# A four-layer graph stack: the first batch's adjacency, source terms, buffers and weights handled another way

## The edit

For batch 0 only, the adjacency is cast by the DMA straight into SBUF (into `shared`, two halves of 512 columns), TensorE turns it by 64 transposes of bf16 blocks into five PSUM banks, and ScalarE (tiles 1, 3, 4, 5, 7) and VectorE (0, 2, 6) copy the eight tiles into AT. The source terms of layer 0, and of head 0 of layer 1, are spread over 128 partitions by a product with a matrix whose columns are all alike, and read from PSUM; the store and load of the row fall away for layer 0. Layer 0 has eight weight buffers instead of three. The two turnings of x and the three projections write separate PSUM banks. The weights of the later layers are prepared on VectorE right after its last layer-0 unit, not after the normalisation. Their loads are issued right after that of x. The transfer of batch 1's adjacency waits for other events. FIRST_OWN_RAMPS has 6 pairs instead of 10. The tables of steps of all engines are drawn up anew for the sections of the start, of batch 0 and of batch 1 (all but SyncE's tables are left out below; the other sections keep theirs, apart from entries of steps that no longer exist).

```diff
@@ L88 of the kernel before @@
     OWN_RAMPS = (4, 8, 21, 24, 27)
-    FIRST_OWN_RAMPS = (3, 5, 8, 11, 14, 17, 20, 23, 26, 29)
+    FIRST_OWN_RAMPS = (5, 10, 15, 20, 25, 29)
     nc.disable_value_cache = True
@@ L309 of the kernel before @@
-        def ring0(b):
...
-            return weight3[:, 0:P0_RING, :] if b == 1 else weight0
+        first_adj = shared[:].rearrange("p r n -> p (r n)").bitcast(BF16).rearrange("p (t n) -> p t n", t=T)
+        first_ring = [weight0[:, q, :] for q in range(P0_RING)] + [s1row[:, q, :] for q in range(S_RING)] \
+            + [yf[:].rearrange("p t d -> p (t d)"), elu[:].rearrange("p t d -> p (t d)")]
+        spread0 = x2[:, 0, :]
+        spread1 = x2[:, 1, :]
+        ident_bf = x2[:, 2, :].bitcast(BF16)[:, 0:P]
+        BY_SCALAR = (1, 3, 4, 5, 7)
+        BY_VECTOR = (0, 2, 6)
+        SCALAR_COPIES = {1: 1, 2: 3, 4: 4, 5: 5, 7: 7}
+        VECTOR_COPIES = {0: 0, 1: 2, 5: 6}
+        FIRST_BANKS = 5
...
+        def first_bank(jt):
...
+            return kp[:, jt % FIRST_BANKS, :].bitcast(BF16)
...
+        def copied(jt):
...
+            return (at_by_scalar, BY_SCALAR.index(jt) + 1) if jt in BY_SCALAR else (at_by_vector, BY_VECTOR.index(jt) + 1)
...
+        def project0_bank(b, g):
...
+            return kp[:, 2 + g, :] if b == 0 and g else fp[:, 0, :]
...
+        def source_rows(b):
...
+            return s1_rows if b else weight3[0:H1, 3, :]
...
+        def ring0(b, jt):
...
+            if b == 0:
+                return first_ring[jt]
+            return (weight3 if b == 1 else weight0)[:, jt % P0_RING, :]
@@ L621 of the kernel before @@
                  store_row=-1, store_sources=0, x=-1),),
-            (dict(adjacency=8, far=-1, out=-1, sources=[1, 2, 4, 5, 7], sources_ahead=[10, 11, 12], spread_row=6,
-                 store_row=3, store_sources=9, x=0),),
-            (dict(adjacency=1, far=6, out=-1, sources=[2, 3, 4, 5, 7], sources_ahead=[11, 12, 13], spread_row=9,
-                 store_row=8, store_sources=10, x=0),),
+            (dict(adjacency=1, far=-1, out=-1, sources=[2, 3, 4, 5, 8], sources_ahead=[10, 11, 12], spread_row=7,
+                 store_row=6, store_sources=9, x=0),),
+            (dict(adjacency=4, far=7, out=-1, sources=[1, 2, 3, 8, 9], sources_ahead=[11, 12, 13], spread_row=6,
+                 store_row=5, store_sources=10, x=0),),
             (dict(adjacency=0, far=5, out=10, sources=[2, 3, 4, 7, 9], sources_ahead=[12, 13, 14], spread_row=8,
@@ L676 of the kernel before @@
                         sp.wait_ge(s1_loaded[h].sem, s1_loaded[h].before(b))
-                sp.dma_start(s1_dram, s1_rows).then_inc(s1_stored.sem, 16)
+                sp.dma_start(s1_dram, source_rows(b)).then_inc(s1_stored.sem, 16)
                 sp.wait_ge(s1_stored.sem, s1_stored.of(b))
@@ L691 of the kernel before @@
             load_x(0)
-            store_row(0)
-            spread_row(0)
-            sp.wait_ge(a_first_half, 16)
-            sp.dma_start_transpose(AT[:, 0, 0:T // 2, :], adj_dram[:, 0:HALF]).then_inc(at_first_half, 16)
-            sp.wait_ge(a_loaded.sem, a_loaded.of(0))
-            sp.dma_start_transpose(AT[:, 0, T // 2:T, :], adj_dram[:, HALF:N]).then_inc(at_ready.sem, 16)
             load(self_w, L2_gnn_self_w, w1_loaded)
@@ L787 of the kernel before @@
                 if b == 1:
-                    pool.wait_ge(at_first_half, 16)
-                    pool.wait_ge(s0_loaded.sem, s0_loaded.of(0))
+                    pool.wait_ge(a_loaded.sem, a_loaded.of(0))
                 pool.dma_start(adj_dram, adj[bass.ds(b, 1)].rearrange("b i j -> (b i) j")) \
@@ L811 of the kernel before @@
             pool.wait_ge(x_loaded.sem, x_loaded.of(0))
-            first = adj[bass.ds(0, 1)].rearrange("b i j -> (b i) j")
-            pool.dma_start(adj_dram[:, 0:HALF], first[:, 0:HALF]).then_inc(a_first_half, 16)
-            pool.dma_start(adj_dram[:, HALF:N], first[:, HALF:N]).then_inc(a_loaded.sem, 16)
+            first = adj[bass.ds(0, 1)].rearrange("b (t p) j -> p (b t) j", p=P)
+            pool.dma_start(first_adj[:, :, 0:HALF], first[:, :, 0:HALF]).then_inc(a_first_half, 16)
+            pool.dma_start(first_adj[:, :, HALF:N], first[:, :, HALF:N]).then_inc(a_loaded.sem, 16)
             schedule(ON_POOL, step)
@@ L833 of the kernel before @@
+            def turn_first_adjacency(jt):
+                if jt == FIRST_BANKS - 1:
+                    pe.wait_ge(self_copied, 1)
+                if jt >= FIRST_BANKS:
+                    done, n = copied(jt - FIRST_BANKS)
+                    pe.wait_ge(done, n)
+                for t in range(T):
+                    last = pe.transpose(first_bank(jt)[:, t * P:(t + 1) * P], first_adj[:, t, jt * P:(jt + 1) * P],
+                                        ident_bf)
+                last.then_inc(adjacency_turned, 1)
...
             def layer0_turn(b, half):
                 if half:
-                    pe.wait_ge(x0T_ready.sem, x0T_ready.of(b, 1))
+                    if b:
+                        pe.wait_ge(x0T_ready.sem, x0T_ready.of(b, 1))
                 else:
...
                 for t in range(T // 2):
-                    last = pe.transpose(fp[:, 0, t * P:(t + 1) * P], x0[:, half * T // 2 + t, :], ident[:])
+                    last = pe.transpose(fp[:, 0 if b else half, t * P:(t + 1) * P], x0[:, half * T // 2 + t, :], ident[:])
                 last.then_inc(x0_turned.sem, 1)
...
                 if g:
-                    pe.wait_ge(h0_ready.sem, h0_ready.of(b, g))
+                    if b:
+                        pe.wait_ge(h0_ready.sem, h0_ready.of(b, g))
                 else:
...
                 for n, t in enumerate(GROUPS[g]):
-                    last = pe.matmul(fp[:, 0, n * (D + 2):(n + 1) * (D + 2)], x0T[:, t * P:(t + 1) * P], rhs0[:],
+                    last = pe.matmul(project0_bank(b, g)[:, n * (D + 2):(n + 1) * (D + 2)], x0T[:, t * P:(t + 1) * P], rhs0[:],
                                      start=True, stop=True)
                 last.then_inc(h0_made.sem, 1)
+                if b == 0 and g == 2:
+                    pe.wait_ge(spread0_made, 1)
+                    for n in range(2):
+                        last = pe.matmul(fp[:, 1 + n, :], spread0, x0T[:, n * HALF:(n + 1) * HALF], start=True, stop=True)
+                    last.then_inc(first_source0, 1)
@@ L863 of the kernel before @@
                 pe.matmul(fp[:, 0, P:P + 1], ones[32:33, :], tmost0[32:33, :], start=True, stop=True).then_inc(T0_spread.sem, 1)
+                if b == 0:
+                    pe.wait_ge(w1_loaded, 80)
+                    pe.transpose(kp[:, 4, 0:P], self_w, ident[:]).then_inc(self_turned, 1)
+                    pe.wait_ge(small_made, 1)
+                    pe.wait_ge(a_first_half, 16)
+                    for jt in range(T // 2):
+                        turn_first_adjacency(jt)
...
+                if b == 0 and jt == 2:
+                    pe.wait_ge(a_loaded.sem, a_loaded.of(0))
+                    for half_tile in range(T // 2, T):
+                        turn_first_adjacency(half_tile)
                 if jt == 0:
-                    if b == 0:
-                        pe.wait_ge(at_first_half, 16)
-                    else:
+                    if b:
                         pe.wait_ge(at_ready.sem, at_ready.of(b))
...
                         pe.wait_ge(sumB_ready.sem, sumB_ready.before(b))
-                if b == 0 and jt == T // 2:
-                    pe.wait_ge(at_ready.sem, at_ready.of(b))
                 pe.wait_ge(weight0_ready.sem, weight0_ready.of(b, jt + 1))
...
                         last = pe.matmul(sums0(b)[:, g, n * (D + 1):(n + 1) * (D + 1)],
-                                         ring0(b)[:, jt % P0_RING, t * P:(t + 1) * P], h0[:, jt, :],
+                                         ring0(b, jt)[:, t * P:(t + 1) * P], h0[:, jt, :],
                                          start=(jt == 0 and n == 0), stop=(jt == T - 1), skip_group_check=True)
@@ L901 of the kernel before @@
                     pe.wait_ge(x1T_ready.sem, x1T_ready.of(b))
+                    pe.wait_ge(spread1_made, 1)
                     for n in range(2):
-                        last = pe.matmul(kp[0:H1, n, :], rhs1[:, D:D + H1], x1T[:, n * HALF:(n + 1) * HALF], start=True,
+                        last = pe.matmul(kp[:, n, :], spread1, x1T[:, n * HALF:(n + 1) * HALF], start=True, stop=True)
+                    last.then_inc(first_source1, 1)
+                    for n in range(2):
+                        last = pe.matmul(kp[0:H1, 3 + n, :], rhs1[:, D:D + H1], x1T[:, n * HALF:(n + 1) * HALF], start=True,
                                          stop=True)
@@ L1098 of the kernel before @@
                     last.then_inc((sum3_turned if x else first_turned).sem, 1)
...
-            def turn_self_weights():
-                pe.wait_ge(w1_loaded, 80)
-                pe.transpose(kp[:, 4, 0:P], self_w, ident[:]).then_inc(self_turned, 1)
@@ L1174 of the kernel before @@
```

(98 more changed lines are left out.)

215 lines of the change are left out of this document (111 added, 104 removed).

## The computation

```
x   (16, 1024, 128) f32      adj (16, 1024, 1024) int32 of 0 and 1
# layer 0
H = x @ W;  s = H @ a_src;  t = H @ a_dst
e = leaky_relu(s[:, :, None] + t[:, None, :], 0.2)
x = layernorm(x + relu(softmax(where(adj > 0, e, -1e9)) @ H))
# layer 1: 8 heads of 16; the same form with its own W and a, e times
#          exp(-0.1 * (max(adj) - adj)), then elu
# layer 2: degree-weighted sum of neighbours @ rel_weights[1], + x @ self_w.T + self_b, layernorm, relu
# layer 3: 4 heads of 32; softmax(mask(Wh Wh^T / sqrt(32))) Wh
```

## Where the time went without the edit

| what | value |
|---|---|
| median of 3 runs | 2477.36 us |
| the profiled execution's own time | 2477.37 us |
| its span | 2475.3 us |
| PE busy | 2232.8 us (90%) |
| DVE busy | 2226.2 us (90%) |
| ACT busy | 1939.2 us (78%) |
| chain that ended last | PE 57%, DVE 22%, issue 10%, ACT 6%, DMA 3% |
| mean granted TensorE clock | 0.974 of full speed |

### Profiler output for the unedited kernel

One profiled execution on the slowest core, in us unless ns is written; L12 is line 12 of the kernel. 1 busy time (PEld: TensorE's weight loads), 2 busy tenths in 40 slices (PEclk: granted clock), 3 DMA queues, 4 the chain that ended last, 5 costly groups with the idle time before them and its releaser, 6 DMA issues.

```text
span 2475.3 us, 56568 instructions
## 1 busy us (share of the span) xinstructions
PE 2232.8 (90%) x23539; PEld 1506.0 (61%) x23629; DVE 2226.2 (90%) x4195; ACT 1939.2 (78%) x2152; POOL 227.8 (9%) x135
## 2 busy tenths in 40 slices
PE   4678999999999999999999999999999999998876
PEld 3567566575756657585665757566575765657431
DVE  3898899999999999999999999999999999999766
ACT  2758798787889878787987879798787978877634
POOL 0001010010101001010010101001010100101010
PEclk9889999999999999999999999999999999999988
DMA  6238034452614445251544526144352624504000
GB/s 132 89 93 162 11 98 84 111 96 70 112 50 123 86 104 103 70 112 44 129 86 96 111 52 126 48 121 95 84 123 44 127 54 121 95 27 85 19 18 17
DMA packets 258799, 212.10 MB, mean 86 GB/s; under 512 B 137648, under 2 KB 235056, under 8 KB 257584
## 3 DMA queue, kind: packets, MB, share of 16 engines
q1 hardware_dynamic: 191424, 135.61, 19.5%
q0 software_dynamic: 67120, 72.88, 19.2%
HBM read 151.78 MB, written 42.53 MB: 79 GB/s over the span
## 4 chain that ended last, share of the span: by engine, by line
PE 57%; DVE 22%; issue 10%; ACT 6%; DMA 3%; POOL 0%; SPq 0%; POOLq 0%; DVEq 0%; ACTq 0%
PE kp L1080 14%; PE kp L1063 10%; PE fp L883 9%; DVE weight L1586 8%; PE fp L954 7%; PE kp L1056 4%; ACT weight L1305 3%; DMA shared<-shared 2%; DVE bstat L1395 2%; PE kp L1004 2%; PE kp L935 2%; DVE yb L1412 2%; PE fp L832 1%; DVE yb L1662 1%; PE fp L972 1%
## 5 line engine op out<-in xcount | busy, mean ns | idle before, releaser
L1257 ACT ACTIVATE ramp<-s1row,tbig 128x1024 bf16<-128x1024 f32 x854 | 913.0, 1147 | 32.1 <-DVE weight L1586 31.1
L1305 ACT ACTIVATE weight<-kp,shift 128x1024 f32<-128x1024 f32 x480 | 510.8, 1110 | 206.7 <-PE kp L1063 190.4
L1586 DVE TENSOR_TENSOR weight<-ramp,AT 128x2048 bf16<-128x2048 bf16 x512 | 609.4, 1220 | 41.8 <-PE fp L954 30.9
L1080 PE MATMUL kp<-weight,w 128*33 128x512 f32 x1920 | 457.6, 600 | 15.7 <-DVE weight L1726 7.3
L954 PEld LDWEIGHTS fp<-vh_parts,weight 128*128 128x128 bf16 x8192 | 391.9, 98 | 100.3 <-DVE weight L1586 52.0
L954 PE MATMUL fp<-vh_parts,weight 128*128 128x102 bf16 x8192 | 425.5, 209 | 29.5 <-DVE weight L1586 22.6
L1726 DVE SCALAR_TENSOR_TENSOR weight<-AT,weight 128x1024 f32<-128x1024 bf16 x272 | 321.6, 1219 | 34.7 <-ACT weight L1305 34.4
L1063 PE MATMUL kp<-shared 32*128 32x512 f32 x1920 | 274.5, 641 | 16.3 <-ACT weight L1305 16.2
L1080 PEld LDWEIGHTS kp<-weight,w 128*33 128x33 f32 x1920 | 94.2, 110 | 310.3 <-issue 225.2
L883 PEld LDWEIGHTS fp<-features,weight 128*128 128x128 f32 x1920 | 218.8, 193 | 38.1 <-issue 37.3
L883 PE MATMUL fp<-features,weight 128*128 128x129 f32 x1920 | 224.2, 278 | 13.3 <-DVE weight L1496 12.6
(11 more groups left out here) (222 smaller groups left out, 2690.4 us busy)
## 6 DMA issues: line engine op xcount, KB each, us to landing
s1row<-s_rows_dram SPq DMA_DIRECT2D x128, 512.0 KB, 4.3
adj_bf_dram<-in_adj_dram POOLq DMA_DIRECT2D x15, 2048.0 KB, 12.8
AT<-minus POOLq DMA_DIRECT2D x15, 2048.0 KB, 18.2
x<-in_x_dram SPq DMA_DIRECT2D x16, 512.0 KB, 5.0
xfT<-s_row_dram SPq DMA_DIRECT2D x16, 512.0 KB, 4.3
out_dram<-elu SPq DMA_DIRECT2D x16, 512.0 KB, 3.2
shared<-shared SPq DMA_DIRECT2D x30, 256.0 KB, 3.6
elu<-x POOLq DMA_DIRECT2D x15, 512.0 KB, 5.2
```

Of the source, the lines that this page charges most:

```text
L1080: last = pe.matmul(kp[side(h), 0, :], values3(b)[:, (2 * J + x) * H3 + h, :], weight3[:, w % P_RING, x * HALF:(x + 1) * HALF], start=(J == ...
L1257: act.activation(ramp[:, u % R_RING, :], s1row[:, h % S_RING, :], ACT.Relu, bias=tbig1[:, jt, h:h + 1], scale=BIG).then_inc(ramp_ready, 1)
L1305: act.activation(weight3[:, w % P_RING, :], score_banks(b, w).rearrange("p a n -> p (a n)"), ACT.Exp, bias=shifts3(b)[:, h:h + 1], scale=R ...
L1586: dve.tensor_tensor(edges[:, u % B_RING:u % B_RING + 2, :], ramp[:, u % R_RING:u % R_RING + 2, :], AT[:, third, jt:jt + 2, :], ALU.min).th ...
```

## Timing with the edit

Run time stayed within half a per cent, down by 0.37%.

The kernel after the change takes 2465.01 us (median of 7 runs, 2461.99 to 2470.87), the kernel before 2473.35 us in 7 runs (2471.11 to 2479.66). The ratio is 0.9963, with a 95% interval of 0.9947 to 0.9979. By the ratio that is 9.2 us less, between 5 and 13; the two medians differ by 8.3 us.

The account below looks back on a forecast made before the run. TensorE was taken to hold batch 0's layer-0 products; the projection comes 3 to 5 us earlier and moved ramps give 0 to 3 us, a sum called 5.5 us: 2471.5 us, between 2464 and 2478.

Parts of the forecast that it names:

- The main cause: Start of batch 0: without the memory round trip of source terms and adjacency, products start near 25 us, not 30.79.
- The landing of the cast adjacency: Start, before TensorE's transposes: the cast adjacency has landed in SBUF by about 21 us.
- The exponent and its columns: Start, before the first layer-0 weights: exponent and columns are ready near 19.5 us without the round trip, an estimate.
- the price of turning on TensorE: Layer-0 loop of batch 0: turning the other four tiles between units adds 3 to 4 us on limiting TensorE.
- The 1.2 us for a copy: Start: two engines copy the turned tiles at about 1.2 us each, estimated from a 1024-wide copy.
- its end of the products: Layer 0 of batch 0: products end near 44 us, not 49.17; 5 us gained out of 6 or more.
- eight buffers help only the two other engines to run ahead: Layer-0 loop of batch 0: eight buffers only let ScalarE and VectorE run ahead; no size given.
- The weights' preparation: After layer 0: 4.2 us of preparation leaves the path, done while TensorE catches up, which saves 1.1 us.
- The added product of head 0: Before the projection: the spread by products adds a second pair of 512-wide products, costing 1.7 to 3.3 us.
- the 13 us from the projection's end up to the first units: Between projection and first layer-1 units: this stretch of 13 us stays as it was.
- the shorter list of own ramps: First sections: four ramp pairs take 6.0 us off VectorE, put 9.1 us onto ScalarE; 0 to 3 us gained.
- The other side that it named: First section: late SBUF landing beside weight loads, and ScalarE limiting, lose 5 us, giving 2480 us; slower 0.08.

## Afterwards

### Why the prediction was right in its direction and too small in its size

The prediction was 2471.5 us, 5.5 to 6 us less than before, between 2464 and 2478; 2465.01 was measured, with 9.2 us less by the ratio. That is inside the range, near its lower end.

The main cause is the one that it named. In the start nothing overlaps batch 0, and its first layer-0 unit waited for two things at once: the source terms, which came back from memory at 25.53 us and were usable on ScalarE from 27.4, and the adjacency, which the DMA had turned only at 29.35. Both are needed, so the later one counts; and since ScalarE takes 1.2 us for the weight that VectorE masks, the source terms alone would have held VectorE until about 28.6 us (an estimate), only 0.7 us less than the adjacency did. With the adjacency alone sent through memory again the kernel took 2476.88 us (ratio 1.0004 to the kernel before), with the source terms alone 2478.47 (1.0004), with both 2480.68 (1.0012): each alone, put back into the changed kernel, gives the whole gain back. With both on chip the first product starts at 22.23 us and not 30.79, the first layer-1 unit at 72.86 and not 81.36, and most of this lead, 7.1 to 7.9 us, is still there two batches later.

Point by point:

- The landing of the cast adjacency was put at 21 us; it was 19.1. TensorE waited until then, so this step alone came 2 us sooner. The exponent and its columns were put near 19.5 us, and ScalarE's first weight did start at 19.44.
- The step that failed was the price of turning on TensorE. The prediction said that products start near 25 us and that 3 to 4 us for the other four tiles hold them up, to an end near 44. The 32 transposes in the loop took 1.95 us, VectorE's copy of a tile 0.69 us where 1.2 was put, the products began at 22.23 and ended at 38.97 us. From the first product to the last it took 16.74 us where 19 was put. At the normalisation the lead was 9.3 us, not 5. The 1.2 us for a copy fits an fp32 operation of this width; the turned tiles are bf16. The Trainium skill, page "VectorE: DVE Perf Modes", section "Why PSUM operands drop a tier", has one doubled mode left for 16-bit operands from PSUM and none for fp32; the trace agrees, with 0.69 us for the bf16 copy and 1.28 us for an fp32 operation on as many elements from PSUM, which took 0.75 us from SBUF.
- The prediction set its end of the products against the old 49.17 us and did not name a wait in it: TensorE stood still for 1.37 us ahead of its last 16 products, for a load of later layers' weights that was issued behind the adjacency's and landed near 46.9 us. The changed kernel issues these loads at the beginning, and 1.5 us, the wait and the step behind it, left the loop.
- TensorE's clock was not in the sum at all. In four kernels TensorE had stood idle for 8 to 16 us ahead of the products, and in all four it began them slowly. With the adjacency through memory the first four microseconds ran at a granted clock of 0.50, the level of 1.2 GHz, and the first 48 products took 8.54 us against 5.52 for the next 48, 3 us more. With the source terms through memory the first 32 took 6.36 us. The kernel before made 19 products in its first 4 us and 95 in the next 10.61, so it paid about 1.9 us there (an estimate from these two rates), and with both paths through memory the first 48 took 7.19 us. In the changed kernel the first transposes run at a mean granted clock of 0.57, before any product could run, and the products right behind them mostly with the clock up: 32 in 4.18 us. With three buffers, and without head 0's product, they took 4.08 us. So the turning seems to give back a part of what it costs. It is not assured: with the old tables the same start had its first 32 products in 6.14 us. These are single executions, and the clock was not varied by itself.
- That eight buffers help only the two other engines to run ahead holds: with three in place of eight, the stretch from the first product to the normalisation grows from 17.61 to 18.40 us, and the products themselves end as soon as before.
- The weights' preparation left the path as forecast, the old wait of 1.1 us with it. It is not wholly hidden: its end at 39.8 us, not that of the products at 38.97, starts the normalisation.
- The added product of head 0 was booked as a cost of 1.7 to 3.3 us, and took 3.75 at a granted clock of 0.50; the projection starts 6.06 us after the turned x1 and not 4.40. That it also buys something was missed: the prediction let the 13 us from the projection's end up to the first units stay (13.06 us before), and it became 12.23. With only this product taken out of the changed kernel, ScalarE waits 3.46 us for the row from memory, with the exponents queued behind that wait, and the first unit comes 2.05 us later, though part of it may be the clock. That is the price of the new order on ScalarE, which puts ramps ahead of the exponents: the kernel before, with the exponents first and no such product, took 19.69 us from the turned x1 to the first unit, and the changed kernel 20.52. Old order and no product might be the best of the three; it was not tried.
- From the shorter list of own ramps 0 to 3 us were expected. With the old list and the old tables the kernel took 2465.67 us (0.9957, against 0.9963 with the new ones): the work moved, ScalarE's wait fell from 5.8 to 2.9 us, but VectorE, freed of eight ramps, then waited 3.9 us ahead of its units and not 0.3, mostly for TensorE, and no time came of it.
- The other side that it named, a late landing and ScalarE limiting the first section, did not come about.

Still open: single starts scatter by 2 us with TensorE's clock, and single executions by some 4 us in later sections with the same code. The 1.7 us that the added product and its neighbours cost ahead of the projection, and the 0.8 us of the buffers, are no larger than that and are read from the timelines alone. Neither the early preparation of the weights nor their early loads were put back by themselves; the 1.5 us of the old wait and its step are read from the traces.

### What to carry to other kernels

Where a first step waits for two transfers that end close together (here they held VectorE until about 28.6 and 29.35 us), taking away one is worth only the distance to the other; look for the second before you judge, and change both. On a stretch with idle engines, compare an engine's added work with what it did at that moment: turning the adjacency cost little on TensorE because half of it ran while TensorE had only been waiting, though it limits the loop that follows. When an engine that works in order waits for a row with other work queued behind, look first at the order: here a product that brings the row sooner was worth 2 us against the new order, and the kernel before, in the old order and without it, took 0.8 us less for the same way.

### What the runs showed of the hardware

- A small store did not come back sooner for being issued sooner. The row of 4 KB was stored at 15.23 us with the adjacency's cast running, and the load that needs it could go only at 20.02, 4.8 us later; with both paths through memory it left at 15.33 and the load went at 19.87, 4.5 us later; in the kernel before it left at 17.51 and the load went at 20.56, 3.05 us later. The terms were back at 25.72, 27.67 and 25.53 us. That the large cast holds the small transfer up is likely, but a part of the cast was under way in all three, and it was not tried by itself.
- TensorE's clock in a start is not the same from kernel to kernel with the same instructions: 32 products in 4.18 us or in 6.14 us (granted 0.92 and 0.61), after 32 transposes in 3.26 us (granted 0.57) or 2.44 us. The Trainium skill, page "TensorE: Matmul & The Clock Gate", section "What's actually happening", has the number of slow matmuls at a kernel's start vary from run to run of one kernel; these two, with the same start in two kernels, agree with it.
- The granted clock of a record is not always the pace. In the kernel before, 19 products took 4.00 us and the next 95 took 10.61, with 1.00 shown for both; with the adjacency through memory the same pace, 18 in 3.95 us, is shown as 0.50. So where no change of the clock is recorded, go by the time of one product.
- Transposes do run at the full clock: 32 of 128x128 bf16 took 1.95 us, 61 ns each, at a granted clock of 1.00 between 26.2 and 28.2 us, and 1.95 us also in the two kernels with three buffers and without head 0's product, after 2.3 to 2.4 us without work. The Trainium skill, page "TensorE: Matmul & The Clock Gate", section "Part 4: PE-mode transpose", has about 275 ns for one within a kernel, and says that the full clock doesn't engage for transposes. The 61 ns are one's share of a row and no contradiction to the time of a single one; on the clock the traces show otherwise and decide: in the changed kernel it rose from 0.50 to 1.00 at 23 us, when TensorE had done nothing since 16.1 us but 32 transposes and the first products, from 22.23 us.
